# The second composed weight of a mixture layer from seven half-size products in place of eight (Trainium2, 8 cores)

## Chip, cores, metric

One Trainium2 chip, eight cores, the same program on each, every core with its own batch entry of 4096 rows. The time is the device time of the slowest core in microseconds. The cores exchange nothing.

## What is computed

Per core, x is [4096, 1024]. An attention block (a gated recurrence with a triangular score matrix, then a feed-forward part of 3072 hidden features) gives a first residual x1. Then, with xn the layernorm of x1:

```python
w = softmax(top_32(logits));  A_sel, B_sel = A[idx], B[idx]      # rank 64 each
W1 = einsum('k,kir,kro->io', w1, A1_sel, B1_sel)     # [1024, 4096]
W2 = einsum('k,kir,kro->io', w2, A2_sel, B2_sel)     # [4096, 1024]
out = x1 + layernorm(gelu(xn @ W1) @ W2)
```

W2 is one matrix product with a contraction of 32 x 64 = 2048: A2 (4096 x 2048) times the scaled B2 (2048 x 1024).

## The kernel before

The program is five streams of instructions, one an engine, each in the order in which it is written, tied by semaphores. TensorE's stages in order: attention with the composition of W1 (`compose`, stored to HBM as w1c_scr), the first feed-forward part in eight groups of four tiles of 128 rows (`up`, `down`), the composition of W2 (L725 to L737), fc1 and fc2 of the composed layer (L742 to L765, again eight groups).

Composition of W2. The selected rows of B2 are gathered by POOL in eight pieces q of 1 MB each (`gather_b2`) into four staging buffers stg2 and scaled by ScalarE into resw2 (L1227, counted by s_r2): [128, 16 k-tiles x 1024] bf16, column half h first. The rows of A2 come as bf16 blocks of four feature blocks (512 output rows) in four indirect DMAs, `gather_a2(n, i)`, into two buffers blk2 (named blkb in the profile, L444). TensorE makes 64 groups j of 16 matmuls [128x128] x [128x512], each into one of four PSUM banks fcb (psC's two halves, psD, psE); ScalarE copies each bank to w2c_b (L1234, counted by s_ce2). Group j waits for copy j - 4.

The stage's start overlaps the end of the first feed-forward part. Tile u = 28 to 31 are its last. Each passes: VectorE `residual(u)` (L1021, yb from PSUM, then statistics L770, L771, L773, L787), POOL `rstd1` (L412, L414), ScalarE `norm_y` (L1173), VectorE `stream(u)` (L1031, x1, then statistics), POOL `rstd1`, ScalarE `norm_x1` (L1180, writes xnrow), SP stores x1 and xnrow (L297, L299). ScalarE's order in that group: tile 28, four scales of B2, tile 29, two, tile 30, two, tile 31, then the copies out of the banks. POOL's order: four gather_b2, four gather_a2(0), tile 28's rstd and add_b2, two gather_b2, tile 29, two gather_b2, tile 30, a wait for s_r2 = 8, four gather_a2(1), tile 31's rstd, the other gathers as blocks are used up. When xn is stored, SP loads W1 back (w1c_b, eight 1 MB pieces, L378), then the first two transposed xnT.

SBUF is laid out by hand: `arena(name, columns, type, kb)` puts a tile at a kB offset, and tiles of stages that follow each other lie over one another.

## Time and profile before

| | |
|---|---|
| runs | 2488.49 us median of 3 (2486.81 to 2585.51) |
| profiled execution, slowest core (7) | span 2494.3 us; spans of the eight cores 2477.0 to 2494.3 |
| TensorE busy | 2304.8 us, 92%, 10820 matmuls |
| VectorE, ScalarE, POOL busy | 915.4, 769.6, 360.9 us |
| mean granted TensorE clock, core 7 | 0.966 |
| composition of W2 | from 1354.8 us to fc1's first matmul at 1599.6 us of the span |

The profile is of one execution. Spans count from its first instruction; a granted clock of 1.00 is 2.4 GHz and 0.50 is 1.2 GHz. A matmul's recorded duration (379 ns) is longer than the distance to the next, since matmuls are pipelined.

### The profile page before, as it was taken

How to read it: one execution, taken by the hardware profiler on the slowest of the kernel's cores; microseconds unless marked ns; L12 is line 12 of the kernel's file. 1: busy time of each engine (PE TensorE's matmuls, PEld its weight loads, DVE VectorE, ACT ScalarE, POOL GpSimd, SP SyncE). 2: the span in 40 equal slices, each digit the busy share in tenths (PEclk: the TensorE clock that was granted, in tenths of full speed). 3: DMA queues.
4: the chain of work that ended last, by engine and by line, in shares of the span. 5: the costliest groups of instructions: out<-in, count | busy, mean ns of one | idle time of the engine just before them, and what ended most of it. 6: DMA issues, size and time to landing. Idle time of an engine off the chain costs nothing.

```text
span 2494.3 us, 30706 instructions; the slowest of 8 cores (2477.0 to 2494.3 us)
## 1 busy us (share of the span) xinstructions
PE 2304.8 (92%) x10820; PEld 1045.7 (42%) x10820; DVE 915.4 (37%) x1546; ACT 769.6 (31%) x1027; POOL 360.9 (14%) x444
## 2 busy tenths in 40 slices
PE   2479999998499999999999799999999999999998
PEld 1234444443144444444444344444444444444443
DVE  5655666654366566655663000001101010100101
ACT  3343333323345334434443211222130312212130
POOL 1221111201013322332223111000000000000000
PEclk9789999999699999999999899999999999999999
DMA  7795445447944443544338844211102111111101
GB/s 187 180 181 134 123 125 132 114 119 199 238 119 142 125 126 110 145 122 131 85 110 240 215 86 84 51 34 51 51 34 68 34 68 29 56 48 37 51 18 51
DMA packets 166567, 265.33 MB, mean 106 GB/s; under 512 B 107665, under 2 KB 107665, under 8 KB 162321
## 3 DMA queue, kind: packets, MB, share of 16 engines
q1 hardware_dynamic: 147122, 198.35, 27.3%
q0 software_dynamic: 14688, 56.63, 12.0%
q10 hardware_dynamic: 4608, 8.39, 0.9%
q8 instruction: 90, 1.47, 0.3%
q14 instruction: 59, 0.48, 0.1%
HBM read 210.90 MB, written 67.11 MB: 111 GB/s over the span
## 4 chain that ended last, share of the span: by engine, by line
PE 86%; DMA 5%; DVE 3%; issue 2%; ACT 1%; POOL 1%; SPq 1%; another core or an unknown queue 0%; DVEq 0%; ACTq 0%; POOLq 0%
PE psC L750 9%; PE psB L761 9%; PE psA L761 9%; PE psD L608 7%; PE psC L689 6%; PE psB L704 6%; PE psA L704 6%; PE psD L750 4%; PE psE L750 4%; PE psA L533 4%; PE psB L533 4%; PE psC L734 4%; PE psD L689 3%; PE psE L689 3%; PE psE L734 2%; PE psD L734 2%
## 5 line engine op out<-in xcount | busy, mean ns | idle before, releaser
L770 DVE BATCH_NORM_STATS2 st<-psA 128x6 f32<-128x512 f32 x16 | 11.2, 699 | 785.2 <-PE psA L761 785.2
L750 PE MATMUL psC<-xnT,w1c_b 128*128 128x512 bf16 x1024 | 231.5, 379 | 1.2 <-ACT w2c_b L1234 1.2
L761 PE MATMUL psA<-w2c_b,gT 128*128 128x512 bf16 x1024 | 223.6, 379 | 0.0
L761 PE MATMUL psB<-w2c_b,gT 128*128 128x512 bf16 x1024 | 223.6, 379 | 0.0
L608 PE MATMUL psD<-blk,resw 128*128 128x512 bf16 x880 | 214.6, 400 | 8.7 <-ACT wst L1115 8.7
L412 POOL TENSOR_TENSOR mva<-mva,powc 128x1 f32<-128x1 f32 x64 | 45.6, 712 | 1129.3 <-DVE mva L787 1129.3
L689 PE MATMUL psC<-h2T,w1a_b 128*128 128x512 bf16 x768 | 176.3, 383 | 2.3 <-DMA h2T<-h2row 2.3
L704 PE MATMUL psA<-w2a_b,mT 128*128 128x512 bf16 x768 | 168.8, 379 | 1.3 <-ACT mT L1218 0.7
L704 PE MATMUL psB<-w2a_b,mT 128*128 128x512 bf16 x768 | 168.4, 379 | 0.0
L1044 DVE SCALAR_TENSOR_TENSOR prel<-prel 128x512 f32<-128x512 f32 x192 | 133.9, 715 | 64.9 <-ACT prel L1213 64.7
L750 PEld LDWEIGHTS psC<-xnT,w1c_b 128*128 128x128 bf16 x1024 | 100.2, 98 | 122.2 <-issue 1.6
L761 PEld LDWEIGHTS psA<-w2c_b,gT 128*128 128x128 bf16 x1024 | 100.3, 98 | 120.7
L761 PEld LDWEIGHTS psB<-w2c_b,gT 128*128 128x128 bf16 x1024 | 100.1, 98 | 120.9
L608 PEld LDWEIGHTS psD<-blk,resw 128*128 128x128 bf16 x880 | 90.2, 103 | 123.1 <-issue 30.4
L1251 ACT ACTIVATE gT<-psC 128x512 bf16<-128x512 f32 x128 | 76.3, 597 | 211.9 <-PE psC L750 211.9
L533 PE MATMUL psB<-wo_b,hT 128*128 128x512 bf16 x512 | 119.0, 386 | 16.3 <-ACT wo_b L1080 16.3
L734 PE MATMUL psC<-resw,blkb 128*128 128x512 bf16 x512 | 115.8, 385 | 19.6 <-ACT w2c_b L1234 19.6
L533 PE MATMUL psA<-wv_b,hT 128*128 128x512 bf16 x512 | 120.9, 391 | 10.2 <-ACT wv_b L1080 10.2
L750 PE MATMUL psD<-xnT,w1c_b 128*128 128x512 bf16 x512 | 121.0, 379 | 0.0
L750 PE MATMUL psE<-xnT,w1c_b 128*128 128x512 bf16 x512 | 120.9, 379 | 0.0
L689 PEld LDWEIGHTS psC<-h2T,w1a_b 128*128 128x128 bf16 x768 | 75.7, 99 | 94.8 <-issue 7.3
L704 PEld LDWEIGHTS psA<-w2a_b,mT 128*128 128x128 bf16 x768 | 75.0, 98 | 92.6 <-issue 2.7
...
## 6 DMA issues: line engine op xcount, KB each, us to landing
...
```

The source lines that it names most:

```text
L412: e.tensor_tensor(m[:, 3:4], m[:, 2:3], powc[:, 0:1], op=ALU.pow).then_inc(*po.up())
L533: mm = e.matmul(ps[:, n * 512:(n + 1) * 512], hT[t % 6][:, c * 128:(c + 1) * 128], w[:, c * 1024 + n * 512:c * 1024 + (n + 1) * 512], star ...
L608: mm = e.matmul(cbank(j), resw[:, (i // 4) * 8192 + q * 512 + (i % 4) * 128:(i // 4) * 8192 + q * 512 + (i % 4 + 1) * 128], blk[n % 2][:, ...
L689: mm = e.matmul(fcb[j % 4], w1a_b[:, c * HA + fb * 128:c * HA + (fb + 1) * 128], h2T[g % 2][:, c * 512:(c + 1) * 512], start=(c == 0), sto ...
L704: mm = e.matmul(psAB[u % 2][:, n * 512:(n + 1) * 512], mT[:, fb * 512 + i * 128:fb * 512 + (i + 1) * 128], w2a_b[:, fb * 1024 + n * 512:fb ...
L734: mm = e.matmul(fcb[j % 4], blk2[n % 2][:, q * 512 + (fb % 4) * 128:q * 512 + (fb % 4 + 1) * 128], resw2[:, h * 8192 + q * 512:h * 8192 + ...
L750: mm = e.matmul(fcb[j % 4], w1c_b[:, o:o + 128], xnT[g % 2][:, c * 512:(c + 1) * 512], start=(c == 0), stop=(c == 7))
L761: mm = e.matmul(psAB[u % 2][:, n * 512:(n + 1) * 512], gT[:, fb * 512 + i * 128:fb * 512 + (i + 1) * 128], w2c_b[:, fb * 1024 + n * 512:fb ...
L770: v.bn_stats(st[p][:, 0:6], src[:, 0:512]).then_inc(*dv.up())
L1044: v.scalar_tensor_tensor(pr, pr, 0.01, pr, op0=ALU.mult, op1=ALU.max).then_inc(s_lk, 1)
L1251: a.activation(gT[:, fb * 512:(fb + 1) * 512], fcb[i % 4], AF.Gelu_apprx_tanh).then_inc(s_ge, 1)
```

## The change

Each pair q of feature blocks (block f and block f + 8) and each half of the contraction (eight k-tiles) cut A2 into four pieces a11, a21 (blocks) and a12, a22; B2 is cut into b11, b21, b12, b22 (column half, contraction half). The 2 x 2 product is made from seven products of eight matmuls (Winograd's form of Strassen's scheme) in place of eight. VectorE makes three sums of B2 pieces and one in place, once (`sum_b2`, bf16, 4096 columns each), and four sums of A2 pieces for each pair (`sum_a2`, bf16, 1024 columns each). Products 1 and 2 accumulate in one bank (bX); 6, 7 and 4 in another (bY); 5 and 3 in a third (bZ). ScalarE copies product 1 (cr) and the finished upper left cell (c11). VectorE adds cr to bY after product 6 (cu), after 7 (cw) and after 4 (c21), and bZ to cw after 5 (C22, count s_c22) and to cu after 3 (c12). The order on TensorE interleaves pair q and pair q - 1. With bf16 sums the result is rounded differently; nothing of the computation is left out.

A2 is laid out on the host by pairs (`by_pair`), so that one pair comes in two indirect DMAs of 1 MB; there are three buffers of half the size. B2's pieces go through five staging buffers, three of them gathered at the start of the last group. The loads of w1c are spread: four after xn's last store, one after product 4 of pair 14, three after the stage; its pieces lie in another order (W1P) and have two semaphores. The new counts are kept on semaphores that earlier stages have finished with (`Later`: `at(n)` is their last value plus n).

```diff
+class Later:
+
+    def __init__(self, sem, last):
+        self.sem = sem
+        self.last = last
+
+    def up(self):
+        return self.sem, 1
+
+    def at(self, n):
+        return self.sem, self.last + n
...
-    a2t_d = din("a2t", [8 * NEXP * 16, 2048])
+    a2t_d = din("a2t", [16 * NEXP * 8, 2048])
...
-    blk2 = [arena(f"blkb{p}", 8192, BF16, (32, 120)[p]) for p in range(2)]
-    stg2 = [arena(f"stgb{p}", 2048, F32, 120 + 8 * p) for p in range(4)]
+    blk2 = [arena(f"blkb{p}", 4096, BF16, (32, 40, 192)[p]) for p in range(3)]
+    stg2 = [arena(f"stgb{p}", 2048, F32, (120, 136, 144, 128, 152)[p]) for p in range(5)]
+    tb1 = arena("tb1", 4096, BF16, 128)
+    tb2 = arena("tb2", 4096, BF16, 152)
+    tb4 = arena("tb4", 4096, BF16, 120)
+    cr = [arena(f"cr{p}", 512, F32, (112, 114)[p]) for p in range(2)]
+    cu = [arena(f"cu{p}", 512, F32, (116, 148)[p]) for p in range(2)]
+    cw = [arena(f"cw{p}", 512, F32, (118, 150)[p]) for p in range(2)]
+    sA = [[arena(f"sa{i}_{p}", 1024, BF16, 136 + 6 * p + 2 * i) for i in range(3)] for p in range(2)]
...
+    bX, bY, bZ = [psC[:, 0:512], psA[:, 0:512]], [psC[:, 512:1024], psA[:, 512:1024]], [psD, psE]
...
+    W1P = (3, 4, 5, 6, 7, 0, 1, 2)
+
+    def w2cell(q, half, h):
+        fb = 16 * (q // 8) + 8 * half + q % 8
+        return w2c_b[:, fb * 1024 + h * 512:fb * 1024 + (h + 1) * 512]
...
-            for n in range(8):
-                e.dma_start(w1c_b[:, n * 4096:(n + 1) * 4096], w1c_d[:, n * 4096:(n + 1) * 4096]).then_inc(s_w1c, 16)
-            for g in range(2):
-                if g == 0:
-                    e.wait_ge(s_cm2, 56)
-                e.dma_start_transpose(xnT[g].rearrange("p (c t) -> p c t", c=8),
-                                      xn_d[g * 512:(g + 1) * 512, :]).then_inc(s_xnT[g], 16)
-            e.wait_ge(s_cm2, 64)
+            def load_w1c(n):
+                p = W1P[n]
+                e.dma_start(w1c_b[:, p * 4096:(p + 1) * 4096], w1c_d[:, n * 4096:(n + 1) * 4096]).then_inc(s_w1c[n // 4], 16)
+
+            def load_xnT(g):
+                e.dma_start_transpose(xnT[g % 2].rearrange("p (c t) -> p c t", c=8),
+                                      xn_d[g * 512:(g + 1) * 512, :]).then_inc(s_xnT[g % 2], 16)
+
+            for n in range(4):
+                load_w1c(n)
...
+            e.wait_ge(*s_p4.at(14))
+            load_xnT(0)
+            e.wait_ge(*s_p4.at(15))
+            load_w1c(4)
+            e.wait_ge(*s_p3.at(16))
+            load_xnT(1)
+            e.wait_ge(*s_c12.at(16))
+            for n in (5, 6, 7):
...
-                if q >= 4:
-                    e.wait_ge(s_r2, q - 3)
+                if q >= 5:
+                    e.wait_ge(s_r2, q - 4)
                 h, i = q // 4, q % 4
-                e.indirect_dma_start(stg2[q % 4], None, b2t_d, bass.IndirectOffsetOnAxis(idxu[:, 1:2], 0),
-                                     element_offset=(h * 4096 + i) * 2048).then_inc(s_stg2[q % 4], 16)
-
-            def gather_a2(n, i):
-                e.indirect_dma_start(blk2[n % 2][:, i * 2048:(i + 1) * 2048], None, a2t_d,
-                                     bass.IndirectOffsetOnAxis(idxu[:, 1:2], 0),
-                                     element_offset=(n * 4096 + i) * 2048).then_inc(s_blk2[n % 2], 16)
+                e.indirect_dma_start(stg2[q % 5], None, b2t_d, bass.IndirectOffsetOnAxis(idxu[:, 1:2], 0),
+                                     element_offset=(h * 4096 + i) * 2048).then_inc(s_stg2[q % 5], 16)
+
+            def gather_a2(q):
+                for i in range(2):
+                    e.indirect_dma_start(blk2[q % 3][:, i * 2048:(i + 1) * 2048], None, a2t_d,
+                                         bass.IndirectOffsetOnAxis(idxh[:, 0:1], 0),
+                                         element_offset=(q * 2048 + i) * 2048).then_inc(s_blk2[q % 3], 16)
...
+                    e.wait_ge(s_f1, 24 * (NG - 1))
+                    e.wait_ge(s_h2, NT)
+                    for p in range(2):
+                        e.wait_ge(s_h2T[p], 16 * 16)
+                    for q in range(3):
+                        gather_b2(q)
                     e.wait_ge(s_f1, 24 * NG)
-                    for q in range(4):
+                    gather_b2(3)
+                    e.wait_ge(s_sqa, 12 * NG)
+                    e.wait_ge(s_sqd, 12 * NG)
+                    gather_b2(4)
+                    gather_a2(0)
+                    for q in range(5, 8):
                         gather_b2(q)
-                    for i in range(4):
-                        gather_a2(0, i)
+                    gather_a2(1)
                 for i in range(4):
...
-            e.wait_ge(s_r2, 8)
-            for i in range(4):
-                gather_a2(1, i)
             rstd1(mv3[1], s_var3, NT, s_rs3)
             rstd1(mv4[1], s_var4, NT, s_rs4)
-            for n in range(2, 8):
-                e.wait_ge(s_cm2, 8 * (n - 1))
-                for i in range(4):
-                    gather_a2(n, i)
+            for p in range(2):
+                e.wait_ge(s_xns[p], 16 * 16)
+            gather_a2(2)
+            for q in range(3, 16):
+                e.wait_ge(*s_p4.at(q - 2))
+                gather_a2(q)
...
-            for j in range(64):
-                n, fb, h = j // 8, 4 * (j // 8) + j % 4, (j % 8) // 4
-                if j in (0, 4):
-                    e.wait_ge(s_r2, j + 4)
-                if j % 8 == 0:
-                    e.wait_ge(s_blk2[n % 2], 64 * (n // 2 + 1))
-                if j >= 4:
-                    e.wait_ge(s_ce2, j - 3)
-                for q in range(16):
-                    mm = e.matmul(fcb[j % 4], blk2[n % 2][:, q * 512 + (fb % 4) * 128:q * 512 + (fb % 4 + 1) * 128],
-                                  resw2[:, h * 8192 + q * 512:h * 8192 + (q + 1) * 512],
-                                  start=(q == 0), stop=(q == 15))
-                mm.then_inc(s_cm2, 1)
-
-            e.wait_ge(s_ce2, 64)
-            e.wait_ge(s_w1c, 8 * 16)
+            def half(bank, lhs, rhs, first, done):
+                for k in range(8):
+                    mm = e.matmul(bank, lhs(k), rhs[:, k * 512:(k + 1) * 512], start=(first and k == 0), stop=(k == 7),
+                                  skip_group_check=not first)
+                mm.then_inc(*done.up())
+
+            def raw(q, h, o):
+                return lambda k: blk2[q % 3][:, (8 * h + k) * 256 + o:(8 * h + k) * 256 + o + 128]
+
+            def summed(q, i):
+                return lambda k: sA[q % 2][i][:, k * 128:(k + 1) * 128]
+
+            def prod1(q):
+                e.wait_ge(s_blk2[q % 3], 32 * (q // 3 + 1))
+                if q < 2:
+                    e.wait_ge(s_r2, 2)
+                if q >= 2:
+                    e.wait_ge(*s_c11.at(q - 1))
+                half(bX[q % 2], raw(q, 0, 0), resw2[:, 0:4096], True, s_p1)
+
+            def prod2(q):
+                if q < 2:
+                    e.wait_ge(s_r2, 4)
+                e.wait_ge(*s_cr.at(q + 1))
+                half(bX[q % 2], raw(q, 1, 0), resw2[:, 4096:8192], False, s_p2)
+
+            def prod6(q):
+                if q >= 2:
+                    e.wait_ge(*s_c21.at(q - 1))
+                e.wait_ge(*s_tb.at(3))
+                e.wait_ge(*s_sa.at(4 * q + 2))
+                half(bY[q % 2], summed(q, 1), tb2, True, s_p6)
+
+            def prod5(q):
+                if q >= 2:
+                    e.wait_ge(*s_c12.at(q - 1))
+                half(bZ[q % 2], summed(q, 0), tb1, True, s_p5)
+
+            def prod7(q):
+                e.wait_ge(*s_sa.at(4 * q + 3))
+                e.wait_ge(*s_cu.at(q + 1))
+                half(bY[q % 2], raw(q, 0, 128), resw2[:, 8192:12288], False, s_p7)
+
+            def prod4(q):
+                e.wait_ge(*s_tb.at(4))
+                e.wait_ge(*s_cw.at(q + 1))
+                half(bY[q % 2], raw(q, 1, 128), tb4, False, s_p4)
+
+            def prod3(q):
+                e.wait_ge(*s_sa.at(4 * q + 4))
+                e.wait_ge(*s_c22.at(q + 1))
+                half(bZ[q % 2], summed(q, 2), resw2[:, 12288:16384], False, s_p3)
+
+            prod1(0)
+            prod2(0)
+            e.wait_ge(s_yb, NT - 1)
+            prod1(1)
+            prod2(1)
+            prod6(0)
+            prod5(0)
+            prod7(0)
+            for q in range(1, 16):
+                if q >= 2:
+                    prod1(q)
+                prod6(q)
+                prod4(q - 1)
+                prod5(q)
+                prod3(q - 1)
+                if q >= 2:
+                    prod2(q)
+                prod7(q)
+            prod4(15)
+            prod3(15)
...
+            def sum_b2():
+                v.wait_ge(s_r2, 8)
+                b11, b21, b12, b22 = (resw2[:, i * 4096:(i + 1) * 4096] for i in range(4))
+                v.tensor_tensor(tb1, b12, b11, op=ALU.subtract).then_inc(*s_tb.up())
+                v.tensor_tensor(b12, b22, b12, op=ALU.subtract).then_inc(*s_tb.up())
+                v.wait_ge(*s_tb.at(1))
+                v.tensor_tensor(tb2, b22, tb1, op=ALU.subtract).then_inc(*s_tb.up())
+                v.wait_ge(*s_tb.at(3))
+                v.tensor_tensor(tb4, b21, tb2, op=ALU.subtract).then_inc(*s_tb.up())
+
+            def sum_a2(q):
+                k3 = lambda t: t.rearrange("p (k m) -> p k m", k=8)
+                b = blk2[q % 3].rearrange("p (k m) -> p k m", k=16)
+                a11, a21, a12, a22 = b[:, 0:8, 0:128], b[:, 0:8, 128:256], b[:, 8:16, 0:128], b[:, 8:16, 128:256]
+                s1, s2, s4 = (k3(t) for t in sA[q % 2])
+                v.wait_ge(s_blk2[q % 3], 32 * (q // 3 + 1))
+                if q >= 2:
+                    v.wait_ge(*s_p3.at(q - 1))
+                v.tensor_tensor(s1, a21, a22, op=ALU.add).then_inc(*s_sa.up())
+                v.wait_ge(*s_sa.at(4 * q + 1))
+                v.tensor_tensor(s2, s1, a11, op=ALU.subtract).then_inc(*s_sa.up())
+                v.tensor_tensor(a21, a11, a21, op=ALU.subtract).then_inc(*s_sa.up())
+                v.wait_ge(*s_sa.at(4 * q + 2))
+                v.tensor_tensor(s4, a12, s2, op=ALU.subtract).then_inc(*s_sa.up())
...
+                    if 4 * g + i == NT - 1:
+                        sum_b2()
+                        sum_a2(0)
                     residual(4 * g + i)
                     if i < 3:
                         stream(4 * g + i)
-            stream(NT - 1)
+
+            def c12(q):
+                v.wait_ge(*s_p3.at(q + 1))
+                v.wait_ge(*s_cu.at(q + 1))
+                v.tensor_tensor(w2cell(q, 0, 1), cu[q % 2], bZ[q % 2], op=ALU.add).then_inc(*s_c12.up())
+
+            def c21(q):
+                v.wait_ge(*s_p4.at(q + 1))
+                v.tensor_tensor(w2cell(q, 1, 0), cr[q % 2], bY[q % 2], op=ALU.add).then_inc(*s_c21.up())
+
+            for q in range(16):
+                if q == 1:
+                    stream(NT - 1)
+                if q + 1 < 16:
+                    sum_a2(q + 1)
+                v.wait_ge(*s_cr.at(q + 1))
+                v.wait_ge(*s_p6.at(q + 1))
+                v.tensor_tensor(cu[q % 2], cr[q % 2], bY[q % 2], op=ALU.add).then_inc(*s_cu.up())
+                if q >= 1:
+                    c21(q - 1)
+                    c12(q - 1)
+                v.wait_ge(*s_p7.at(q + 1))
+                v.tensor_tensor(cw[q % 2], cr[q % 2], bY[q % 2], op=ALU.add).then_inc(*s_cw.up())
+                v.wait_ge(*s_p5.at(q + 1))
+                v.wait_ge(*s_cw.at(q + 1))
+                v.tensor_tensor(w2cell(q, 1, 1), cw[q % 2], bZ[q % 2], op=ALU.add).then_inc(*s_c22.up())
+            c21(15)
+            c12(15)
...
+                if g == NG - 1:
+                    a.wait_ge(s_f1, 24 * NG)
+                    for q in range(3):
+                        scale_b2(q)
                 for i in range(4):
                     u = 4 * g + i
                     if i < 3:
                         norm_y(u)
                         norm_x1(u)
                     if g == NG - 1:
-                        for q in ((0, 1, 2, 3), (4, 5), (6, 7), ())[i]:
-                            a.wait_ge(s_stg2[q % 4], 16 * (q // 4 + 1))
-                            a.activation(resw2[:, q * 2048:(q + 1) * 2048], stg2[q % 4], AF.Copy,
-                                         scale=sw[:, 1:2]).then_inc(s_r2, 1)
-            norm_y(NT - 1)
-            norm_x1(NT - 1)
-            for j in range(64):
-                fb, h = 4 * (j // 8) + j % 4, (j % 8) // 4
-                a.wait_ge(s_cm2, j + 1)
-                a.activation(w2c_b[:, fb * 1024 + h * 512:fb * 1024 + (h + 1) * 512], fcb[j % 4], AF.Copy).then_inc(s_ce2, 1)
+                        for q in ((3, 4), (5, 6), (7,), ())[i]:
+                            scale_b2(q)
+
+            def c11(q):
+                a.wait_ge(*s_p2.at(q + 1))
+                a.activation(w2cell(q, 0, 0), bX[q % 2], AF.Copy).then_inc(*s_c11.up())
+
+            for q in range(16):
+                a.wait_ge(*s_p1.at(q + 1))
+                if q >= 2:
+                    a.wait_ge(*s_c21.at(q - 1))
+                a.activation(cr[q % 2], bX[q % 2], AF.Copy).then_inc(*s_cr.up())
+                c11(q)
+                if q == 1:
+                    norm_y(NT - 1)
+                    norm_x1(NT - 1)
...
+    def by_pair(t):
+        return np.ascontiguousarray(t.reshape(NEXP, 8, 8, 2, 2, 8, 128).transpose(3, 5, 0, 1, 2, 4, 6).reshape(16 * NEXP * 8, 2048))
...
```

## Rows read from the trace of the kernel before

**Rows 1.** The page: span and part 1, busy us.
```profile
span 2494.3 us, 30706 instructions; the slowest of 8 cores (2477.0 to 2494.3 us)
...
PE 2304.8 (92%) x10820; PEld 1045.7 (42%) x10820; DVE 915.4 (37%) x1546; ACT 769.6 (31%) x1027; POOL 360.9 (14%) x444
```

**Rows 2.** Chain of waits, inside the stage: start us, us, what.
```profile
1398.11 3.45 PE psD L734 x16
```

**Rows 3.** Windows inside the stage; the header names the columns.
```profile
core 7: us, PE busy (x) PEld busy (x) DVE busy (x) ACT busy (x) POOL busy (x), PEclk, DMA share, GB/s
...
1400.00:1420.00 20.00, 20.00 (x95) 9.05 (x93) 0.00 (x0) 3.58 (x6) 3.85 (x4) 1.00 1.01 304
...
1398.00:1598.00 200.00, 200.00 (x928) 90.67 (x927) 0.00 (x0) 34.63 (x58) 22.65 (x24) 1.00 0.50 109
```

**Rows 4.** Timeline: start us, us, engine, line, operation [idle before it <-releaser].
```profile
1338.57 1.24 ACT L1180 ACTIVATE xnrow<-x,mvc 128x1024 bf16<-128x1024 f32 x1 [4.78 <-POOL mvc L414]
...
1354.76 7.07 PE L734 MATMUL psC<-resw,blkb 128*128 128x512 bf16 x32
...
1380.14 1.24 ACT L1173 ACTIVATE yb<-yb,mvb 128x1024 f32<-128x1024 f32 x1 [6.59 <-POOL mvb L414]
1381.69 1.23 DVE L1031 TENSOR_TENSOR x<-yb,xo 128x1024 f32<-128x1024 f32 x1 [11.52 <-ACT yb L1173]
...
1385.08 0.15 DVE L787 TENSOR_SCALAR mvc<-mvc 128x1 f32<-128x1 f32 x1 [0.46 <-DVE mvc L773]
...
1386.51 1.24 ACT L1180 ACTIVATE xnrow<-x,mvc 128x1024 bf16<-128x1024 f32 x1 [5.13 <-POOL mvc L414]
1387.66 1.06 ACT L1234 ACTIVATE w2c_b<-psC 128x512 bf16<-128x512 f32 x2
...
1388.38 9.73 PE L734 MATMUL psC<-resw,blkb 128*128 128x512 bf16 x32 [19.64 <-ACT w2c_b L1234]
...
1392.12 4.22 SPq L378 DMA_DIRECT2D w1c_b<-w1c_scr  x8
...
1599.57 3.61 PE L750 MATMUL psC<-xnT,w1c_b 128*128 128x512 bf16 x16 [1.16 <-ACT w2c_b L1234]
...
1668.63 3.62 PE L761 MATMUL psB<-w2c_b,gT 128*128 128x512 bf16 x16
1668.90 0.70 DVE L770 BATCH_NORM_STATS2 st<-psA 128x6 f32<-128x512 f32 x1 [283.67 <-PE psA L761]
1669.52 0.68 DVE L771 BATCH_NORM_STATS2 st<-psA 128x6 f32<-128x512 f32 x1
1670.30 0.21 DVE L773 BATCH_NORM_AGGREGATE mva<-st 128x2 f32<-128x12 f32 x1
```

**Rows 5.** Timeline of TensorE in the attention stage, where it waits for VectorE.
```profile
107.44 0.59 PE L594 MATMUL psC<-vt,pm 128*128 128x512 bf16 x2 [2.12 <-DVE ab L954]
...
333.23 0.56 PE L571 MATMUL psE<-lg,cst_sb 128*128 128x4 f32 x2 [3.06 <-DVE lg L822]
```

**Rows 6.** Windows, granted clock around and after such waits; columns as rows 3.
```profile
95.00:110.00 15.00, 10.65 (x49) 4.59 (x49) 13.64 (x23) 7.57 (x6) 6.19 (x7) 1.00 0.94 232
334.00:338.00 4.00, 4.00 (x11) 1.49 (x10) 2.87 (x6) 0.00 (x0) 1.77 (x2) 0.50 0.43 131
1390.00:1392.00 2.00, 2.00 (x6) 0.76 (x5) 0.00 (x0) 0.00 (x0) 0.00 (x0) 0.50 0.26 97
```

**Rows 7.** Groups of instructions: line, operation, shapes, count | busy us, mean ns | idle.
```profile
L1014 DVE TENSOR_TENSOR lob<-accw,hib 128x3072 bf16<-128x3072 f32 x1 | 3.4, 3357 | 0.2 <-DVE hib L1010 0.2
...
L1010 DVE CAST hib<-accw 128x3072 bf16<-128x3072 f32 x1 | 1.8, 1760 | 0.1
...
L1227 ACT ACTIVATE resw<-stgb,sw 128x2048 bf16<-128x2048 f32 x8 | 15.5, 1990 | 2.1 <-DMA stgb<-b2t,idxu 2.1
L1234 ACT ACTIVATE w2c_b<-psE 128x512 bf16<-128x512 f32 x16 | 9.6, 598 | 42.6 <-PE psE L734 42.6
```

**Rows 8.** Windows over one set of four gathers of A2; columns as rows 3.
```profile
1461.00:1462.00 1.00, 1.00 (x6) 0.46 (x5) 0.00 (x0) 0.00 (x0) 0.94 (x1) 1.00 0.00 0
1462.00:1463.00 1.00, 1.00 (x6) 0.48 (x5) 0.00 (x0) 0.00 (x0) 0.76 (x1) 1.00 0.61 45
...
1473.00:1474.00 1.00, 1.00 (x7) 0.47 (x5) 0.00 (x0) 0.00 (x0) 0.00 (x0) 1.00 0.51 98
```

More of the change, by code:

```diff
@@ L181, in build_program @@
     gT = arena("gT", 32 * 512, BF16, 0)
-    xnT = [arena(f"xnT{p}", 8 * 512, BF16, 32 + 8 * p) for p in range(2)]
+    xnT = [arena(f"xnT{p}", 8 * 512, BF16, 40 - 8 * p) for p in range(2)]
     x1r = [arena(f"x1r{p}", D, F32, 112 + 4 * p) for p in range(2)]
@@ L236, in build_program @@
     s_xns = [sem(f"s_xns{p}") for p in range(2)]
[L237 to L240 removed]
+    s_stg2 = [sem(f"s_stgb{p}") for p in range(5)]
+    s_blk2 = [sem(f"s_blkb{p}") for p in range(3)]
+    s_r2 = sem("s_r2")
+    s_p1, s_p2, s_p3, s_p4, s_p5, s_p6, s_p7 = (Later(s_x[p], 16 * len(range(p, NT, XR))) for p in range(7))
+    s_cr, s_cu, s_cw, s_c11 = (Later(s_stg[p], 16 * 4) for p in range(4))
+    s_c12, s_c21 = (Later(s_x[p], 16 * len(range(p, NT, XR))) for p in (7, 8))
+    s_c22, s_tb, s_sa = (Later(s_hT[p], 16 * len(range(p, NT, 6))) for p in (2, 3, 4))
+    s_w1c = [sem(f"s_w1c{n}") for n in range(2)]
     s_xnT = [sem(f"s_xnT{p}") for p in range(2)]
@@ L745, in _ @@
                     j = g * 32 + fb
-                    if j >= 4:
+                    if j < 4:
+                        e.wait_ge(*(s_c11, s_c21, s_c12, s_c12)[j].at(15 if j < 3 else 16))
+                    else:
                         e.wait_ge(s_ge, j - 3)
+                    if g == 0 and fb % 16 == 0:
+                        e.wait_ge(s_w1c[fb // 16], 64)
                     for c in range(8):
-                        o = (fb // 4) * 4096 + c * 512 + (fb % 4) * 128
+                        o = W1P[fb // 4] * 4096 + c * 512 + (fb % 4) * 128
                         mm = e.matmul(fcb[j % 4], w1c_b[:, o:o + 128], xnT[g % 2][:, c * 512:(c + 1) * 512],
@@ L1180, in norm_x1, with scale_b2 @@
                 a.activation(xnrow[u % 2], x1[u % 2], AF.Identity, bias=m[:, 4:5], scale=m[:, 3:4]).then_inc(s_xn, 1)
+            def scale_b2(q):
+                a.wait_ge(s_stg2[q % 5], 16 * (q // 5 + 1))
+                a.activation(resw2[:, q * 2048:(q + 1) * 2048], stg2[q % 5], AF.Copy, scale=sw[:, 1:2]).then_inc(s_r2, 1)
             j = NLOOP
```

15 lines of the change are left out of this document (7 added, 8 removed).

## Prediction

> **What bounds the kernel now.** The page first: span and busy shares [rows 1] say that TensorE is busy 92% of the 2494.3 us, so a product that is dropped counts in full wherever TensorE does not wait. Then the chain of waits over the stage of the second composed weight [rows 2]: from 1398.11 to the end of the stage it is nothing but TensorE, 16 matmuls each 3.454 us, 0.2159 us a matmul. A window [rows 3] says the same: 200 us, TensorE busy 200, granted clock 1.00, DMA share 0.50, VectorE idle. Last the timeline round the start of the stage, where an idle time and its releaser stand in brackets [rows 4]. The stage begins at 1354.76, fills four banks, and from 1368.74 TensorE stands 19.64 us for ScalarE's first copy out of a bank. ScalarE had waited 6.59 for POOL's rstd of tile 31, which in POOL's queue stands behind the wait for the whole of resw2 and the four issues of gather_a2(1); norm_y, x1 and norm_x1 of tile 31 follow, until 1387.75. TensorE resumes at the lower of its two levels (clock 0.50, 1.2 GHz [rows 6]): its first 32 matmuls take 9.73 us instead of 6.91, 2.8 lost. So the stage is 1599.57 - 1354.76 = 244.8 us: 1024 x 0.2159 = 221.1, wait 19.6, clock 2.8, hand-over 1.2.
>
> **What is removed.** 64 groups of 16 matmuls become 16 pairs x 7 products x 8 = 896 matmuls, 193.5 us: 27.6 us less, all on the path if nothing else is late. The question is what is late.
>
> **Prices of the new work.** ScalarE makes two copies of 0.60 a pair (L1234 [rows 7]) where it made four. VectorE, idle here before, gets five additions of 512 columns from a bank, 0.70 each as the bank read of 1668.90 [rows 4], and four bf16 additions of 1024 columns (sum_a2). No row shows a tensor_tensor with both sources in bf16. Bounds: an f32 tensor_tensor takes 3.36 us for 3072 columns (L1014 [rows 7]) and 1.23 for 1024 (L1031 [rows 4]), that is 0.16 and one column in 1.04 ns; the one-source cast takes 1.76 for 3072 (L1010 [rows 7]), 0.16 and half of that a column. They go by the bytes read: 24 KB a partition in 3.36, 12 KB in 1.76. Two bf16 sources are 4 bytes a column, as the cast, so I take its rate: 0.69 us for 1024 columns, 2.29 for 4096; the other end is 1.23 and 4.43. VectorE: DVE Perf Modes in the Trainium skill (section on the perf-mode tier table) gives bf16 tensor_tensor two columns a cycle and f32 one; [rows 7] agree for f32, and its other half is the value I take. sum_a2 with one dependent gap is about 3.1 us (5.2 at the other end).
>
> **The steady loop.** VectorE's load, 3.1 + 5 x 0.70 = 6.6 us, fits in a pair's 56 x 0.2159 = 12.09. Its order does not. sum_a2(q+1) overwrites the sums that prod3(q-1) reads and waits for it, and prod3(q-1) is the fifth of the pair's seven products; cu(q) stands behind sum_a2(q+1) in VectorE's queue; prod7(q), the seventh, waits for cu(q). Only prod2(q), 1.73 us, covers it. From the end of prod3: 0.27 to VectorE's start (1668.63 to 1668.90); then the first addition 0.69, a gap of about 0.14 before the dependent one (0.10 before 1670.30, a little more where two sources are awaited), three starts 0.62 apart (1668.90 to 1669.52), and 0.70 for cu: 3.39; and 0.15 back to TensorE (the copy of 1387.66, 0.57 long, to 1388.38) [rows 4]: 3.81. Wait per pair 3.81 - 1.73 = 2.08 us. It happens for q = 2 to 14, 13 pairs: 27.0 us. What queues behind cu (c21, c12, then cw and C22) ends before its readers, each with two products or more in between; the last cw, before prod4(15), has none: 1.0 us. The clock: a stage with waits of 2.1 us in ten has it at 1.00, one of 3.06 us took it to 0.50 [rows 5, 6], so I charge nothing.
>
> The gathers hide: four issues from about 1461.0 move bytes from 1462.4 to 1473.5, or 1474 with the tail [rows 8], 2.9 us each; now two a pair. gather_a2(q+3) is issued when prod4(q) ends and lands 0.8 (POOL's wake, an estimate) + 1.6 + 5.8 = 8.2 us later; sum_a2(q+3) waits for prod3(q+1), at least 12.1 + 3.5 = 15.6 us after the issue. After the loop fc1 starts at once, its first banks being free; the 1.2 hand-over goes. The three w1c loads left for then (some 10 us) and the second xnT lie beside 27.6 us of fc1 before their first use. If that cover failed, at most their 10 us.
>
> **The start.** The b2 gathers go out earlier and POOL is free for the rstd of tiles 28 to 31, which removes POOL's queue. But a serial chain takes its place: VectorE's order is sum_b2, sum_a2(0), residual(31), sum_a2(1), cu(0), cw(0), C22(0), stream(31), sum_a2(2), cu(1), and gather_a2(2) writes over xnrow and so waits for tile 31's last store. Step by step:
> - resw2 complete. ScalarE ends norm_x1(28) at 1339.8. For tiles 29 and 30 each: two scales of 1.99, norm_y to x1 1.55, x1 to the end of norm_x1 6.06 (1380.14, 1381.69, 1386.51 + 1.24): 11.6. One more scale: 1339.8 + 23.2 + 2.0 = 1365.0 [rows 4, 7]. If tile 30's input is late, up to 4 more.
> - sum_b2: 4 x 2.29 + 0.3 = 9.5; sum_a2(0) 3.1: 1377.6. TensorE's prod1 and prod2 of pairs 0 and 1 lie beside this.
> - residual(31) and statistics 3.2 (as 1381.69 to 1385.23 less the gap of 0.46 there, plus 0.1), sum_a2(1) 3.1, cu(0) 0.7: 1384.6.
> - prod7(0) 1.7 + 0.3, cw(0) and C22(0) 1.5: 1388.1.
> - x1(31) and statistics 3.5, POOL to ScalarE 1.3, norm_x1 1.24 (1381.69 to 1387.75): 1394.1.
> - xn's store until SP goes on (1387.75 to 1392.12 [rows 4], less the start) 4.3: 1398.4.
> - gather_a2(2): alone 1.6 + 2 x 2.9 = 7.4 [rows 8]. SP issues four w1c loads at the same instant; shared equally, 1.6 + 4 x 2.9 = 13.2. No row shows these gathers landing beside w1c; I take the middle, 10.3: 1408.7.
> - sum_a2(2) 3.1, cu(1) and hand-over 0.8: prod7(1) starts at 1412.6. TensorE has stood since prod3(0), about 1393.5, for 19 us, as long as before, and pays the 2.8 of clock again.
>
> DMA: Bandwidth & Descriptors in the Trainium skill (section SWDGE vs HWDGE vs iDMA) says that each DMA engine serves the two kinds of queue in turn. The stretch beside w1c has a share of 1.01 [rows 3]: they collide, but the row does not say who yields; by the rule the gather takes the 13.2 and all ends 2.9 us later.
>
> **Sum.** From 1412.6: prod7(1), 14 pairs of seven, prod4(15), prod3(15) = 101 products x 1.727 = 174.5, clock 2.8, last cw 1.0, loop waits 27.0: fc1 starts at 1617.9 against 1599.57, 18.3 us later. So 27.6 saved, 1.2 hand-over saved, against 27.0 in the loop and some 20 more of waits at the start (19 before prod7(1), and about 20 between prod1(0) and prod7(0), where before there was one of 19.6). All after it is unchanged. From the profiled span: 2494.3 + 18.3 = 2512.6; that execution lies 5.8 above the median of the runs, 2488.49, so against the median **2507**.
>
> **Rivals.** (1) Additions at one column a cycle, for it every tensor_tensor row, against it the two rows by bytes. sum_b2 +8.5, three sum_a2 +2.1 each: +14.9. The loop's path is 1.23 + 0.14 + 3 x 1.15 + 0.70 + 0.42 = 5.9, wait 4.2 a pair, +27.8: 2550. That is past the 3.06 us at which the clock fell, up to 2.8 a pair more: 2550 to 2586, say 2570. (2) The clock falls on the 2.08 us waits although [rows 6] say no: 1.7 to 2.8 a pair, 22 to 36: 2529 to 2543. (3) The other side: the start does not bind. If gather_a2(2) has landed and been summed by 1393.5, when prod3(0) ends, the 19 us and 2.8 of clock go: 2485, 4 us faster than before. It decides at a landing near 1390, 19 us earlier than I have it. For it: only its place over xnrow ties it to tile 31. Against: store, gather and sum are in series by semaphores, and stream(31) is behind C22(0). (4) Not done as said: excluded, k runs over 8.
>
> **Chances and range.** Forecast 0.72, (1) 0.08, (2) 0.07, (3) 0.08, other 0.05. Its own bounds: the gather -2.9 to +2.9, resw2 up to 4 later, 0.2 a pair either way in hand-overs (2.6), 3 for the median: 2499 to 2518. With (3) it holds 8 in 10: 2484 to 2518. About 2% (50 us) is what a measurement of this kernel tells from no change; (1) and a part of (2) are beyond it: faster 0.01, same 0.88, slower 0.11.
>
> **What would show it.** TensorE: 896 matmuls on the new lines; prod7 waiting for VectorE's cu 13 times, near 2.1 us (0 if the loop is wrong, 4.2 in rival 1), and once near 19 us, ended by gather_a2(2). Additions of 0.69 and 2.29 us. ScalarE's eighth scale ending near 1365. Granted clock 1.00 through the loop (rival 2: falls in it). The forecast is wrong if the loop's waits sum to under 15 or over 40 us.

## The result: 2514 us against 2489, one per cent slower

| | before | changed |
|---|---|---|
| median of the runs on the same chip | 2489.05 us | 2514.23 us |
| ratio, with its 95% interval | | 1.009 (1.0071 to 1.0109) |
| spans of the eight cores | 2477.0 to 2494.3 | 2495.0 to 2514.9 |
| stage of W2, first product to fc1, mean of the cores | 244.6 us | 268.0 us |

The difference is under 2%, but the interval leaves out 1: it is slower. Single runs took up to 2774 us in a disturbed state of the chip; the ratio leaves them out, the medians of the table do not (without them 2488.5 and 2511.8).

The page of the changed kernel, span and part 1, answers to [rows 1]: 35.6 us less of TensorE's recorded busy time in a span that is 20.6 longer.

```profile
span 2514.9 us, 30689 instructions; the slowest of 8 cores (2495.0 to 2514.9 us)
...
PE 2269.2 (90%) x10480; PEld 1031.6 (41%) x10692; DVE 1016.8 (40%) x1695; ACT 750.3 (30%) x995; POOL 364.7 (15%) x444
```

(PEld counts every load of weights: 128 fewer than 10820, as 896 is to 1024. 212 of the matmuls' records are missing here, so the 35.6 is too large.) TensorE's waits in the stage, core 0, the slowest: engine and line <- releaser: us in total, times, the longest. Where [rows 4] had one wait of 19.6, there are now 19.

```profile
PE psA L777 <- DVE cu L1214: 37.4, 7, 26.5
PE psC L777 <- DVE cu L1214: 16.6, 8, 3.9
PE psC L777 <- ACT cr L1414: 12.6, 1, 12.6
PE psC L777 <- DVE sa L1170: 2.4, 1, 2.4
PE psA L777 <- DVE cw L1219: 0.9, 1, 0.9
PE psA L777 <- ACT cr L1414: 0.8, 1, 0.8
```

Thirteen of the fifteen waits for cu are the loop's. Its timeline around one pair (columns as [rows 4]), L1168 to L1173 being sum_a2 and L1214 cu:

```profile
1511.99 1.89 PE L777 MATMUL psE<-resw,sa 128*128 128x512 bf16 x8
...
1513.71 1.89 PE L777 MATMUL psC<-resw,blkb 128*128 128x512 bf16 x7
1513.98 0.69 DVE L1168 TENSOR_TENSOR sa<-blkb 128x1024 bf16<-128x1024 bf16 x1 [7.15 <-PE psE L777]
1514.78 0.69 DVE L1170 TENSOR_TENSOR sa<-sa,blkb 128x1024 bf16<-128x1024 bf16 x1
...
1515.99 0.69 DVE L1173 TENSOR_TENSOR sa<-blkb,sa 128x1024 bf16<-128x1024 bf16 x1
1516.59 0.68 DVE L1214 TENSOR_TENSOR cu<-cr,psC 128x512 f32<-128x512 f32 x1
...
1517.42 1.89 PE L777 MATMUL psC<-resw,blkb 128*128 128x512 bf16 x8 [1.82 <-DVE cu L1214]
```

VectorE idles 7.15 us for prod3 (psE), does four additions and only then cu, whose bank had been full since before; TensorE has prod2 (1513.71) to fill the time and then stands 1.82 us. The next such wait ends at 1531.48: 14.06 us a pair, where 56 matmuls need 12.09. The window of the loop answers to [rows 3]: the clock stays at 1.00, VectorE is busy 40%.

```profile
core 0: us, PE busy (x) PEld busy (x) DVE busy (x) ACT busy (x) POOL busy (x), PEclk, DMA share, GB/s
...
1425.00:1600.00 175.00, 152.45 (x687) 67.44 (x699) 70.63 (x111) 14.33 (x24) 22.52 (x24) 1.00 0.45 78
```

The start, same columns as [rows 4]: L1354 is the eighth scale, L1153 the first sum of B2, L488 gather_a2(2) and, right behind it, gather_a2(3).

```profile
1346.26 1.89 PE L777 MATMUL psC<-resw,blkb 128*128 128x512 bf16 x8
1347.59 2.34 POOL L494 TENSOR_TENSOR xr<-xr,b2bc 128x1024 f32<-128x1024 f32 x1 [10.82 <-DMA xr<-xb_scr]
...
1358.12 1.99 ACT L1354 ACTIVATE resw<-stgb,sw 128x2048 bf16<-128x2048 f32 x1
...
1360.20 2.29 DVE L1153 TENSOR_TENSOR tb<-resw 128x4096 bf16<-128x4096 bf16 x1 [4.51 <-ACT resw L1354]
...
1370.84 1.89 PE L777 MATMUL psC<-tb,sa 128*128 128x512 bf16 x8 [2.40 <-DVE sa L1170]
...
1378.38 3.57 PE L777 MATMUL psC<-resw,blkb 128*128 128x512 bf16 x8 [3.93 <-DVE cu L1214]
...
1391.65 3.22 SPq L411 DMA_DIRECT2D w1c_b<-w1c_scr  x4
1392.30 1.03 POOL L488 DMA_INDIRECT blkb<-a2t,idxh  x1 [4.52 <-DMA xn_scr<-xnrow]
...
1396.13 0.94 POOL L488 DMA_INDIRECT blkb<-a2t,idxh  x1 [0.30 <-issue]
...
1413.04 0.69 DVE L1168 TENSOR_TENSOR sa<-blkb 128x1024 bf16<-128x1024 bf16 x1 [26.39 <-DMA blkb<-a2t,idxh]
...
1416.47 3.57 PE L777 MATMUL psA<-resw,blkb 128*128 128x512 bf16 x8 [26.53 <-DVE cu L1214]
...
1620.16 3.62 PE L861 MATMUL psC<-xnT,w1c_b 128*128 128x512 bf16 x16
```

From its issue at 1392.30 gather_a2(2) took 20.7 us to VectorE's first use of it at 1413.04 (15.5 to 21.3 by core, mean 18.7), while SP's four loads of w1c lay beside it. The DMA view of just this stretch, 1392.3 to 1413, has both queues, q1 that of the loads and q0 that of the gathers:

```profile
q1 hardware_dynamic: 487, 3.60, 55.6%
q0 software_dynamic: 313, 1.15, 36.2%
```

(packets, MB, share of 16 engines). The gather is 1.05 MB as it is counted here. While it ran, the loads moved 3.60 MB of the 4.19 that the four are (up to 3.9 on the other cores) and took 11.5 us of all engines, the gathers 7.5.

### The profile page after: what moved, and what is told of

It reads as the page before. It is cut to its first block, busy times and chain, and to the rows that moved or that the text cites. A ratio compares the mean times of both kernels' runs of the same rounds, so it can differ in the third digit from the quotient of the medians.

```text
span 2514.9 us, 30689 instructions; the slowest of 8 cores (2495.0 to 2514.9 us)
## 1 busy us (share of the span) xinstructions
PE 2269.2 (90%) x10480; PEld 1031.6 (41%) x10692; DVE 1016.8 (40%) x1695; ACT 750.3 (30%) x995; POOL 364.7 (15%) x444
## 4 chain that ended last, share of the span: by engine, by line
PE 83%; DMA 6%; DVE 4%; issue 3%; ACT 1%; SPq 1%; POOL 1%; DVEq 0%; POOLq 0%; ACTq 0%
PE psA L875 9%; PE psC L861 9%; PE psB L875 9%; PE psD L658 7%; PE psC L739 7%; PE psA L754 6%; PE psB L754 6%; PE psE L861 4%; PE psD L861 4%; PE psB L583 4%; PE psA L583 4%; PE psD L739 3%; PE psE L739 3%; PE psA L777 2%; PE psC L777 2%
## 5 line engine op out<-in xcount | busy, mean ns | idle before, releaser
L754 PEld LDWEIGHTS psB<-w2a_b,mT 128*128 128x128 bf16 x768 | 75.1, 98 | 90.7
```

What stands on the lines that cost most here:

```text
L754: mm = e.matmul(psAB[u % 2][:, n * 512:(n + 1) * 512], mT[:, fb * 512 + i * 128:fb * 512 + (i + 1) * 128], w2a_b[:, fb * 1024 + n * 512:fb ...
```

## Experiments

Each stage figure below is the mean over the eight cores, from the first product to fc1. Ratios are against the kernel before, run on the same chip.

**The loop's order.**

```diff
-                if q + 1 < 16:
+                if q < 2:
                     sum_a2(q + 1)
...
                 v.tensor_tensor(cu[q % 2], cr[q % 2], bY[q % 2], op=ALU.add).then_inc(*s_cu.up())
                 if q >= 1:
                     c21(q - 1)
                     c12(q - 1)
+                if 2 <= q < 15:
+                    sum_a2(q + 1)
```

> From pair 2 on, VectorE's queue holds cu(q), c21(q-1), c12(q-1) ahead of sum_a2(q+1) instead of behind it; nothing else is changed, the same instructions run. Theory (the loop's wait is VectorE's order: cu stands behind four additions that wait for prod3): the 13 waits of 1.82 us for cu go, 23.6 us, and prod6(q+1) finds its sums done, since prod2, prod7 and prod1 lie between; the period falls from 14.06 to 12.1-12.2 us and the time from 2514 to about 2490. Rival (the loop has a second limit close behind, the gathers, the copies or VectorE's reads of the banks, so another wait takes the place): the period stays above 13 us and the time is 2500 or more.

Measured 2488.66 us, 0.9988 (0.9966 to 1.0011); stage 242.0. Timeline, core 7, one pair:

```profile
1515.97 0.69 DVE L1214 TENSOR_TENSOR cu<-cr,psC 128x512 f32<-128x512 f32 x1 [1.97 <-PE psC L777]
1520.88 3.62 PE L777 MATMUL psC<-resw,blkb 128*128 128x512 bf16 x16
...
1521.82 0.68 DVE L1168 TENSOR_TENSOR sa<-blkb 128x1024 bf16<-128x1024 bf16 x1
```

cu is done 6 us before prod7 comes (1522.6), prod2 and prod7 run as one group of 16, and the next pair's cu stands at 1528.06, 12.09 later. All 13 waits are gone, with nothing in their place: 25.6 us from a permutation of one queue (13 x 1.97 by the period). The start is as it was.

**The w1c loads.**

```diff
             for n in range(4):
+                e.wait_ge(*s_p4.at(2 * n + 4))
                 load_w1c(n)
```

> The four early w1c loads of 1 MB go out one at a time, after prod4 of pairs 3, 5, 7 and 9, instead of at the instant of gather_a2(2); all else as in the changed kernel. Theory A (the four loads took 13 us of gather_a2(2)'s 20.7): it lands about 7.4 us after its issue, the wait before prod7(1) on core 0 falls from 26.5 to about 13, the time to about 2501, and the loop's gathers keep ahead of their readers although one load lies beside each of four of them. Theory B (gather_a2(3), issued right behind on the same queue, is what slowed it, as prod4(0) is done by then): the gather stays near 13 us or more, the wait at 20 or more, the time at 2508 or more.

Measured 2504.12, 1.006 (1.0026 to 1.0093); stage 259.3. Timeline, core 0:

```profile
1386.38 1.03 POOL L490 DMA_INDIRECT blkb<-a2t,idxh  x1 [4.24 <-DMA xn_scr<-xnrow]
...
1395.58 0.69 DVE L1170 TENSOR_TENSOR sa<-blkb 128x1024 bf16<-128x1024 bf16 x1 [14.57 <-DMA blkb<-a2t,idxh]
...
1399.02 3.57 PE L779 MATMUL psA<-resw,blkb 128*128 128x512 bf16 x8 [15.22 <-DVE cu L1216]
```

The gather takes 9.2 us instead of 20.7 (mean of the cores 9.8 instead of 18.7). Theory A holds; 7.4 was too low by 2.4, probably because gather_a2(3) is still beside it (no run has neither). The loop kept its 13 waits of 1.82 and no other.

**The second gather alone.**

```diff
             for q in range(3, 16):
+                if q == 3:
+                    e.wait_ge(s_blk2[2], 32)
                 e.wait_ge(*s_p4.at(q - 2))
```

> POOL issues gather_a2(3) only when gather_a2(2) has landed, instead of right behind it; w1c's four loads stay at their early place; all else as in the changed kernel. With the loads moved away and gather_a2(3) left there, gather_a2(2) took 9.1 us from its issue, against 20.7 in the changed kernel and 7.4 by the rows of before. Theory A (the loads hold it up, the second gather for under 2 us): it still takes 18 to 20 us, the wait before prod7(1) stays at 19 to 26 by core, the time at 2511 to 2514. Theory B (with the loads there, the two gathers share what the loads leave, so each costs the other about as much as itself): it falls to 13 us or less and the time to 2507 or less.

Measured 2513.88, 1.0089 (1.007 to 1.0108); stage 266.5, gather_a2(2) 17.3 us (mean; 17.3 on core 0 too), the wait 22.2 to 25.3. Theory B falls: beside the loads the second gather costs the first 1.4 us at most. At most, because the three other runs in which this start is unchanged (the loop's order, and the two with a longer chain below) have means of 18.3, 17.9 and 18.7 us.

**Half of the loads.** The same edit as for the loads, with `if n >= 2:` ahead of the wait.

> Two of w1c's four early loads stay at the instant of gather_a2(2), the other two go out after prod4 of pairs 7 and 9. If the price is the bytes that go past the gather while it runs: in the changed kernel the loads land 6.4, 12.9, 19 and 24.6 us after the first issue, and the first half of the gather at 13.9; with two of them gone the second half, which took 6 us beside the third load, takes 3 to 4: the gather 16 to 17 us in place of 20.7, the time 2510. If it is the first loads' place in the queues alone (the third and fourth cost nothing) it stays at 20 and 2514; if each load costs the same, half of the 11.6 us go: 15 and 2508.5.

Measured 2510.35, 1.0076 (1.0062 to 1.0089); stage 263.3; gather 14.0 us (mean). With 0, 2 and 4 loads the gather takes 9.8, 14.0 and 18.7: each load of 1 MB adds 2.1 to 2.4, the last two as much as the first two. The expectation was written for core 0, and there the gather took 16.6 us: that and the time are what "the bytes that go past" had (16 to 17, 2510), while the even steps of the mean are what "each load costs the same" had. This run does not part the two; what falls is that only the first loads count. The queues agree with both: the two loads moved all their 2.10 MB while the gather ran, as the four moved 3.6 to 3.9 of 4.19. The mistake was to let the gather wait for no more of the loads than its own length: it pays for nearly all of their bytes.

**Another place for the third buffer.**

```diff
-    blk2 = [arena(f"blkb{p}", 4096, BF16, (32, 40, 192)[p]) for p in range(3)]
+    blk2 = [arena(f"blkb{p}", 4096, BF16, (32, 40, 160)[p]) for p in range(3)]
-    W1P = (3, 4, 5, 6, 7, 0, 1, 2)
+    W1P = (7, 4, 5, 6, 3, 0, 1, 2)
...
             rstd1(mv3[1], s_var3, NT, s_rs3)
-            rstd1(mv4[1], s_var4, NT, s_rs4)
-            for p in range(2):
-                e.wait_ge(s_xns[p], 16 * 16)
+            e.wait_ge(s_yb, NT)
             gather_a2(2)
+            rstd1(mv4[1], s_var4, NT, s_rs4)
```

> The third gather buffer lies over xr, which is free after the residual of tile 31, instead of over xnrow, and gather_a2(2) is issued between that tile's two rstd; the first early w1c load goes to the place so left, the fifth to xr's. The four early w1c loads stay where they are in time. Theory (only the place over xnrow ties gather_a2(2) to tile 31's last store): issued near 1377 instead of 1392.3, landed near 1385 before w1c starts, prod7(1) follows prod3(0) at about 1390.6 instead of 1416.5 and the clock does not fall there: 26 + 1.8 us less, 2486. Rival (the transfers beside w1c only move: gather_a2(3) and (4) land late instead): waits of 10 us or more at sum_a2(3) or (4), and a time of 2497 or more.

Measured 2491.76, 1.0009 (0.9998 to 1.002); stage 248.3. Timeline, core 0:

```profile
1374.84 1.29 POOL L488 DMA_INDIRECT blkb<-a2t,idxh  x1 [0.17 <-issue]
...
1387.32 0.69 DVE L1167 TENSOR_TENSOR sa<-blkb 128x1024 bf16<-128x1024 bf16 x1 [3.09 <-PE psD L776]
...
1390.76 3.17 PE L776 MATMUL psA<-resw,blkb 128*128 128x512 bf16 x8 [3.54 <-DVE cu L1213]
```

sum_a2(2) now waits for prod3(0) (psD), no longer for a DMA. The long wait (25.0 in the mean) is 3.54 here and 4.7 at most on the other cores. The rival, with waits of 10 us or more, falls, but something of it is there: on cores 0, 3 and 5 sum_a2(4) waited for gather_a2(4), which now ran beside the loads, and one wait of the loop became 2.5, 3.1 and 3.7 us, with the lower clock behind it. Core 5:

```profile
1417.22 0.69 DVE L1167 TENSOR_TENSOR sa<-blkb 128x1024 bf16<-128x1024 bf16 x1 [9.00 <-DMA blkb<-a2t,idxh]
...
1420.66 3.47 PE L776 MATMUL psA<-resw,blkb 128*128 128x512 bf16 x8 [3.66 <-DVE cu L1213]
```

5 us more were expected of the edit: besides this, the remaining 3.5 us still took the clock to its lower level (eight matmuls in 3.17), and 26 was worked out for the slowest core.

**The three edits together.**

> The three edits together: cu ahead of sum_a2 from pair 2 on, the third buffer over xr, the four w1c loads spread over the loop. If the loop's and the start's losses are separate, they add: 2514 - 23.6 - 27.7 = 2463, 26 below the kernel before (the product dropped in full less what is left of the start's waits). If one hides behind the other, or the moved loads now hold up the loop's gathers, which have less time in a shorter loop (prod4(q) to sum_a2(q+3), two pairs of 12.1 less than before), it is 2470 or more.

Measured 2465.51, 0.9904 (0.988 to 0.9928); stage 220.9. The stage's gains of 26.0 and 19.7 add to 45.7, measured 47.1: the two losses were separate. With the loads moved as well, the late gather_a2(4) of the run before is gone.

**A longer chain ahead of cu.**

```diff
                 v.wait_ge(*s_sa.at(4 * q + 2))
+                for _ in range(2 if q >= 3 else 0):
+                    v.tensor_tensor(s4, a12, s2, op=ALU.subtract).then_inc(*dv.up())
+                    v.wait_ge(*dv.now())
                 v.tensor_tensor(s4, a12, s2, op=ALU.subtract).then_inc(*s_sa.up())
```

> The last addition of sum_a2 (s4) is done three times over from q = 3 on, each waiting for the one before, which writes the same values: 2 x 0.79 us more in VectorE's queue ahead of cu(q), for 13 pairs. Theory (the loop's wait is the length of VectorE's chain from prod3 to cu, less prod2): the 13 waits grow from 1.82 to 3.4 us, 20.5 us in all, 2535 if the granted clock stays at 1.00. Open is the clock: a wait of 3.06 us in the kernel before, and of 3.54 in the run with the third buffer over xr, had it at 0.50 behind them; if each of the 13 does the same, up to 2 us a pair come on top, 2561. Rival (the loop's wait has another cause, VectorE has slack): under 10 us more, 2524 or less.

Measured 2558.81, 1.026 (1.0241 to 1.028), 42 us above the changed kernel by the ratios. Then with `range(1 ...)`:

> As the run with the last addition done three times, but twice: one extra addition of 0.79 us ahead of cu(q) for 13 pairs, the changed kernel otherwise. The waits should be 1.82 + 0.79 = 2.6 us, 10.3 us in all: 2525 if the granted clock stays at 1.00 as behind the 1.82 us; if it falls behind 2.6 us as behind the 3.41, each seventh product takes some 1.4 us longer and it is 2543. Which of the two is open; the prediction's rival of a clock that falls in the loop had 1.7 to 2.8 a pair.

Measured 2539.92, 1.0189 (1.0169 to 1.0209), 25 us above it. Timelines of TensorE, core 0, first the one extra addition, then the two:

```profile
1448.45 1.89 PE L777 MATMUL psA<-resw,blkb 128*128 128x512 bf16 x8 [2.61 <-DVE cu L1217]
...
1463.30 3.10 PE L777 MATMUL psC<-resw,blkb 128*128 128x512 bf16 x8 [2.61 <-DVE cu L1217]
```

```profile
1521.13 3.31 PE L777 MATMUL psA<-resw,blkb 128*128 128x512 bf16 x8 [3.41 <-DVE cu L1217]
...
1538.21 3.30 PE L777 MATMUL psC<-resw,blkb 128*128 128x512 bf16 x8 [3.41 <-DVE cu L1217]
```

The waits are 1.82, 2.61 and 3.41 us, 0.79 and 0.80 longer each time: VectorE's chain is the wait. What differs is the clock. Behind 1.82 us all 13 prod7 run at full rate (1.89 as recorded); behind 2.61 four of 13 do and nine take 2.40 to 3.41; behind 3.41 none does. These counts hold on each of the eight cores. The windows of 1440 to 1600 have a granted clock of 1.00 in the changed kernel and

```profile
1440.00:1600.00 160.00, 133.88 (x560) 56.87 (x558) 64.44 (x100) 11.94 (x20) 18.76 (x20) 0.93 0.38 66
```

```profile
1440.00:1600.00 160.00, 128.95 (x524) 54.03 (x522) 64.48 (x100) 11.35 (x19) 16.92 (x18) 0.89 0.34 60
```

with one and with two additions. So 10.3 us of added waits brought 14 us of clock on top, and 20.5 us brought 22. The length of the wait does not settle it alone: in the start of the changed kernel the clock was at 0.50 behind a wait of 2.27 us on core 1, and stayed at 1.00 behind one of 3.93 us on core 2. Core 1, then core 2:

```profile
1369.78 3.45 PE L777 MATMUL psC<-tb,sa 128*128 128x512 bf16 x8 [2.27 <-DVE sa L1170]
```

```profile
1376.75 1.89 PE L777 MATMUL psC<-resw,blkb 128*128 128x512 bf16 x8 [3.93 <-DVE cu L1214]
```

**The start, reordered (on top of the three edits).**

```diff
                     if 4 * g + i == NT - 1:
-                        sum_b2()
                         sum_a2(0)
                     residual(4 * g + i)
+                    if 4 * g + i == NT - 1:
+                        sum_b2()
...
-                if q == 1:
-                    stream(NT - 1)
-                if q < 2:
-                    sum_a2(q + 1)
...
                 v.tensor_tensor(cu[q % 2], cr[q % 2], bY[q % 2], op=ALU.add).then_inc(*s_cu.up())
+                if q == 1:
+                    stream(NT - 1)
                 if q >= 1:
                     c21(q - 1)
                     c12(q - 1)
-                if 2 <= q < 15:
+                if q < 15:
                     sum_a2(q + 1)
```

> On top of the three edits together (2465.5): in VectorE's queue sum_a2(0) and the residual of tile 31 stand ahead of sum_b2, where it sat idle for resw2, instead of behind; cu(0) and cu(1) go ahead of sum_a2(1), stream(31) and sum_a2(2). Counted from the end of the eighth scale: prod6(0) after 7.1 us instead of 10.7, prod7(0) right behind prod5(0), 7.5 us earlier than now; prod7(1) without its wait of 3.5; the clock falls once for the wait for the eighth scale. 2465.5 - 11 - up to 2 = 2453. Rival (the new first link is elsewhere, the input of tile 31 or gather_a2(0) coming late, so that sum_b2 now waits behind the residual): 2462 or more.

Measured 2455.96, 0.9854 (0.9838 to 0.987); stage 209.0. As expected, but for 3 us; of the start's waits only those for ScalarE's copies remain (9.3 to 14.1 by core).

**The start, filled (on the three edits, without the one above).**

ScalarE's order and VectorE's ahead of tile 31:

```diff
-                        for q in ((3, 4), (5, 6), (7,), ())[i]:
+                        for q in ((3, 4), (5, 6, 7), (), ())[i]:
                             scale_b2(q)
...
                     if 4 * g + i == NT - 1:
-                        sum_b2()
+                        v.wait_ge(s_r2, 7)
                         sum_a2(0)
+                        sum_b2()
                     residual(4 * g + i)
```

and, in words: ScalarE's norm_y(30) goes behind c11(0), norm_y(31) and norm_x1(30) behind c11(1), norm_x1(31) behind c11(2); VectorE's stream(30) behind cu(1), stream(31) behind cu(2), and sum_a2(q + 1) behind c12(q - 1) for every q; POOL's rstd for norm_x1 of the two tiles behind gather_a2(2) and gather_a2(4).

> On top of the three edits together (2465.5, not on top of e7_start): ScalarE does the eighth scale right behind the sixth and seventh, 8.7 us of idle earlier, and its first two copies out of the banks ahead of tile 30's two norms; VectorE does sum_a2(0) and sum_b2 behind the residual of tile 30, where it sat idle for 12.8 us, then the residual of tile 31, and both streams (tiles 30 and 31) inside the loop, behind cu(1) and cu(2); POOL's two last rstd move along. Theory (the prediction's first link, resw2 complete, is only ScalarE's order, and all of the start's waits follow from it): the waits before prod2(0), prod6(0), prod7(0) and prod7(1) shrink from 19 us to 3 or less, the stage takes 197 us instead of 221 and the time is near 2443. Rival (the eighth gather lands late whatever the order, behind the other traffic, or the loads for tile 31 do): the wait for the eighth scale stays at 8 us or more and the time at 2451 or more.

Measured 2447.74, 0.9823 (0.9806 to 0.9839); stage 199.8. TensorE's waits in the stage, core 5, the slowest:

```profile
PE psC L781 <- DVE cu L1215: 1.3, 1, 1.3
PE psA L781 <- DVE cw L1224: 0.9, 1, 0.9
PE psA L781 <- ACT cr L1419: 0.8, 1, 0.8
PE psC L781 <- ACT cr L1419: 0.8, 1, 0.8
PE psC L781 <- DMA blkb<-a2t,idxh: 0.6, 1, 0.6
```

896 matmuls take 193.5 us; the stage takes 197.7 to 202.6, so the dropped product is now paid out in full, and the kernel is 1.8% faster than the one before. Of the 44.8 us that the stage lost against the kernel before, 27.6 are the product; the rest comes out of the start's wait of 19.6 and its clock, which that kernel has too. Whether reordering its start would win them without the seven products was not run. The edit moves things in three queues at once; the run does not tell what each is worth. That the wait for the eighth scale was ScalarE's order and not a late gather is shown.

Four cores (0, 1, 2, 7) still wait 3.1 to 5.6 us for cr(1). Their traces have the reason, though no run removed it: cr(1) stands behind norm_y(30) in ScalarE's queue, and that waits for POOL's rstd of tile 30, whose two operations on one column take 2.59 and 1.8 to 1.95 us. They take 0.55 and 0.26 where VectorE makes no sum of B2 beside them. On these four cores the rstd falls into sum_b2, and one of the sums takes 4.4 instead of 2.29. Core 0:

```profile
1344.20 4.44 DVE L1160 TENSOR_TENSOR tb<-resw,tb 128x4096 bf16<-128x4096 bf16 x1
1346.45 2.59 POOL L457 TENSOR_TENSOR mvb<-mvb,powc 128x1 f32<-128x1 f32 x1
...
1349.22 1.95 POOL L459 TENSOR_SCALAR mvb<-mvb 128x1 f32<-128x1 f32 x1 [0.17 <-POOL mvb L457]
...
1351.26 1.24 ACT L1348 ACTIVATE yb<-yb,mvb 128x1024 f32<-128x1024 f32 x1 [4.77 <-POOL mvb L459]
```

## Why the prediction came out as it did

The time, 2514.2, lies inside the range and 7 us above the forecast (5 by the 2511.8), on the slower side of "no change". One step missed its own bounds all the same, as told below. By its steps:

- **Product dropped, 27.6 us.** Right; it can be seen in full only where nothing else is late (last run).
- **Prices of the additions**, 0.69 and 2.29 us with both sources in bf16, 0.68 from a bank: measured so, which takes rival 1 away. VectorE: DVE Perf Modes in the Trainium skill (section on the perf-mode tier table) has two columns a cycle for them, and the 2.29 us for 4096 columns agree.
- **The loop.** The order of VectorE's queue was the right mechanism: two experiments, one that removes the wait and one that lengthens it, show it. Size: 2.08 us a pair predicted, 1.97 by the period (14.06 - 12.09), 25.6 for 13 instead of 27.0. The gathers hid, as said; last cw 0.94; no hand-over.
- **The clock in the loop.** 1.00, as forecast from [rows 5, 6]; rival 2 did not occur. But it was 0.8 us away, not far: the waits of 2.61 us had the clock down nine times of 13, and I had no row between 2.12 and 3.06. Outside the loop I charged one fall of 2.8; prod7(0) also ran at the lower clock (3.57), 1.7 us on the chain of the start that I had at nothing.
- **The chain of the start.** Each of its links is in the trace in the order given. Waits between prod1(0) and prod7(0): 19.7 us, forecast about 20. resw2 was complete 13.9 us after the stage's begin on core 0 instead of 10.2: POOL's rstd of tile 30 stood behind its addition for tile 31, which waited 10.82 us for its load (1347.59). I had allowed up to 4 for it.
- **gather_a2(2): the step that failed.** "Alone 7.4, shared equally 13.2, I take the middle, 10.3": it took 20.7 on the slowest core, 18.7 in the mean, outside both bounds. Two things were wrong. I let the gather wait for no more of the loads than its own length, where nearly all of the four loads' bytes went past while it ran, 2.1 to 2.4 us a load (9.8, 14.0, 18.7). And I overlooked gather_a2(3), which goes out right behind since prod4(0) is long done: 1.4 us at most. The Trainium skill (DMA: Bandwidth & Descriptors, section SWDGE vs HWDGE vs iDMA) has the DMA engines serve the two kinds of queue in turn. I had turned that into the same 13.2; in the gather's 20.7 us the engines' time went 55.6% to the loads and 36.2% to the gathers, not half and half.
- **Rival 3, the start that does not bind**, had 2485: with the buffer elsewhere it is 2491.8, a wait of 3.5 us and its clock being left.

The sum for core 0: prod7(1) was forecast 57.8 us after the stage's begin and came after 70.2: 3.7 late from resw2, 10.4 from the gather, less 1.7 in the other links (1.7 more for prod7(0)'s clock, 3.4 less in the rest, 1.2 of it in the store's landing); from there 205.3 were forecast and 203.7 measured. The long wait before prod7(1) was 26.5 instead of 19. So core 0's stage was 10.8 us longer than forecast, yet its span, 2514.9, is only 2.3 above the 2512.6 of the sum: I had started from core 7, whose stage began at 1354.76 before, and core 0, now the slowest, began at 1346.26. In the mean of the cores the stage grew by 23.5 us, forecast 18.3. With core 7's begin, core 0's stage would have given a time above the range, so that the time lies inside although the gather missed its bounds by 7.5 us is in part luck.
